# Layers h1 and h2 by 20 products (8 matmuls of 342 columns each) in place of 7 (16 of 512)

### What does this kernel compute?

```python
def _L0_attn_ref(x, Wq, Wk, Wv, Wa, ba, Wo, gamma, beta):
    residual = x
    mu = jnp.mean(x, axis=-1, keepdims=True)
    var = jnp.var(x, axis=-1, keepdims=True)
    xn = (x - mu) / jnp.sqrt(var + LN_EPS) * gamma + beta
    ...
    q, k, v = heads(xn @ Wq), heads(xn @ Wk), heads(xn @ Wv)
    alpha = jax.nn.sigmoid(heads(xn @ Wa + ba))
    k = k / jnp.maximum(jnp.linalg.norm(k, axis=-1, keepdims=True), NORM_EPS)
    def step(S, inp):
        q_t, k_t, v_t, a_t = inp
        S = a_t[..., None] * S + k_t[..., None] * v_t[..., None, :]
        return (S, jnp.einsum('bhji,bhj->bhi', S, q_t))
    _, outs = lax.scan(step, S0, (q, k, v, alpha))
    ...
    return out @ Wo + residual

def _L0_ffn_ref(x, w1_w, w1_s, w2_w, w2_s, h1_w, h1_s, h2_w, h2_s, w3_w, w3_s):
    def _tlin(x, w, s):
        return jnp.einsum('bsi,oi->bso', x, w) * s
    h = silu(_tlin(x, w1_w, w1_s)) * _tlin(x, w2_w, w2_s)
    h = jax.nn.gelu(_tlin(h, h1_w, h1_s), approximate=False)
    h = jax.nn.gelu(_tlin(h, h2_w, h2_s), approximate=False)
    return _tlin(h, w3_w, w3_s)

xn = _layernorm(x)                       # x: 8 x 2048 x 1024
x = x + _L0_attn_ref(xn, ...) + _L0_ffn_ref(xn, ...)
```

### What was edited?

In h1 and h2 the block scheme is another one. The weights of a group are a grid of 2 output chunks (c and c + 16) by 4 quarters of the input channels, the inputs a grid of 4 quarters by 3 token tiles of 342 columns (1,026; the last two columns are set to zero). The 2 x 3 output tiles come from 20 products in place of 24; each product has 8 matmuls of 342 columns. Before, the same outputs (2 chunks, 1,024 tokens) took 7 products of 16 matmuls with 512 columns. There are 16 groups in each of the two layers and two halves, 64 in all.

For each group VectorE forms 14 sums of weight blocks of 128 x 1,024, and 7 sums of partial results in PSUM. ScalarE makes 10 copies of a bank (to SBUF, or to the bank where the next products accumulate) and 6 gelus of 342 columns. The partial sums are carried through six banks, so most products wait for a copy made after an earlier one, and three products of a group (10, 2, 3) are placed among the first of the next group. Input sums (`b_sum`, 16 per layer) are made in pieces ahead, the rest while the first groups run. Weights are loaded in nine pieces of 256 KB per group into 16 slots. w3 keeps the 7-product scheme, with its input sums formed from the new layout; its ring shares the bytes of the 16 slots, and several of its loads wait for late products of the last group. Buffers of the attention part are moved to other addresses.

```diff
...
+THIRD = 342
+ROW = 3 * THIRD
...
+def scheme_order():
+    order = []
+    for g in range(N_SP):
+        first, last = g % N_PAIR == 0, g % N_PAIR == N_PAIR - 1
+        before = g > 0
+        order.append((g, "16"))
+        order += [(g - 1, "2")] * before + [(g, "20")]
+        order += [(g - 1, "10")] * before + [(g, "15")]
+        order += [(g - 1, "3")] * before + [(g, "9")]
+        order += [(g - 1, "1")] * (not first) + [(g, "13"), (g, "6"), (g, "17"), (g, "19"), (g, "8"), (g, "11")]
+        order += [(g, "1")] * last + [(g, "14"), (g, "5"), (g, "18"), (g, "4"), (g, "12"), (g, "7")]
+    return order + [(N_SP - 1, "10"), (N_SP - 1, "2"), (N_SP - 1, "3")]
+S_ORDER = scheme_order()
+S_AT = {step: n + 1 for n, step in enumerate(S_ORDER)}
+S_WEIGHT = {"16": "x1", "20": "a22", "15": "x2", "9": "x3", "6": "x7", "13": "a11", "19": "a14", "18": "x4",
+            "12": "x6", "7": "x5", "2": "x10", "17": "x8", "14": "a21", "10": "x9", "3": "a23r", "8": "x11",
+            "11": "x12", "5": "x13", "1": "a13", "4": "x14"}
+S_INPUT = {"16": "e16", "20": "b22", "15": "b12", "9": "e9", "6": "b33", "13": "b13", "19": "b42", "18": "e18",
+           "12": "b43", "7": "b23", "2": "e2", "17": "e17", "14": "b11", "10": "e10", "3": "e3", "8": "b21",
+           "11": "b41", "5": "e5", "1": "b32", "4": "b31"}
+S_BANK = {"16": 0, "20": 0, "15": 0, "9": 0, "6": 0, "13": 5, "19": 5, "18": 5, "12": 5, "7": 5, "2": 5,
+          "17": 3, "14": 3, "10": 3, "3": 3, "8": 4, "11": 4, "5": 4, "1": 2, "4": 1}
...
+            def load_a(h, g, name):
+                before, back = A_BEFORE[name][g % 2]
+                bg, s_ = g - back, A_SLOT[name][g % 2]
+                if bg >= 0:
+                    if LAST_USE[before]:
+                        gp.wait_ge(pe_s, s_count(h, bg, LAST_USE[before]))
+                    if before in READ_LAST:
+                        gp.wait_ge(ve_x, x_made(h, bg, int(READ_LAST[before][1:])))
+                elif 8 <= s_ < 12:
                     gp.wait_ge(pe_wu, w_all(h))
                     gp.wait_ge(ve_u, N_U * h + 2 * W_END)
-                elif before >= 0:
+                elif s_ < 2 or s_ >= 12:
                     gp.wait_ge(pe_u, u_all(h))
-                oc = c + (LAYER_PAIRS[st] if j in (RA21, RA22) else 0)
+                st, c = g // N_PAIR, g % N_PAIR
+                k0 = NQ * (int(name[2]) - 1)
+                gp.dma_start(out=aslot[s_][:, :],
+                             in_=layer_w[st][c + N_PAIR * (int(name[1]) - 1), :, k0:k0 + NQ, :].rearrange(
...
+                    if g == N_SP - 1:
+                        load_weights(h, 0, RA11)
+                load_a(h, N_SP - 1, "a23r")
...
+            def s_bank(h, g, name):
+                n = x_count(h, g)
+                if name == "16":
+                    if g:
+                        pe.wait_ge(ac_p, p_copied(h, g - 1, "s13"))
+                    else:
+                        pe.wait_ge(ve_u, N_U * (h + 1) - 1)
+                elif name == "20":
+                    pe.wait_ge(ac_p, p_copied(h, g, "s22"))
+                elif name == "15":
+                    pe.wait_ge(ac_p, p_copied(h, g, "s14"))
+                elif name == "9":
+                    pe.wait_ge(ac_p, p_copied(h, g, "s23"))
+                elif name == "13":
+                    pe.wait_ge(ac_p, p_copied(h, g, "t2"))
+                elif name == "17":
+                    pe.wait_ge(ac_p, p_copied(h, g, "t3"))
+                elif name == "8":
+                    pe.wait_ge(ac_p, p_copied(h, g, "t5"))
...
+            def s_product(h, g, name):
+                s_bank(h, g, name)
+                s_weight(h, g, name)
+                s_input(h, g, name)
+                w, bank = a_vec(g, S_WEIGHT[name]), tile[S_BANK[name]]
+                b = b_op(g // N_PAIR, S_INPUT[name], 0, NQ)
+                for kc in range(NQ):
+                    op = pe.matmul(bank[:, 0:THIRD], w[:, kc * 128:(kc + 1) * 128], b[:, kc, :],
+                                   start=(name == "16" and kc == 0), stop=True, skip_group_check=True)
+                op.then_inc(pe_s, 1)
...
+                for g, name in S_ORDER:
+                    s_product(h, g, name)
...
+            def b_sum(h, st, name, q=None):
+                c0, c1 = (0, NQ) if q is None else B_PIECES[q]
+                def b(of):
+                    return b_op(st, of, c0, c1)
+                def after(of):
+                    b_done(ve, h, st, of, None if of in B_LATE else q)
+                if name == "21":
+                    op = ve.tensor_tensor(b("b21"), b("b21"), b("b22"), ALU.subtract)
+                elif name == "13":
+                    op = ve.tensor_tensor(b("b13"), b("b13"), b("b23"), ALU.add)
+                elif name == "11":
+                    op = ve.tensor_tensor(b("b11"), b("b11"), b("b41"), ALU.add)
...
+            def a_sum(h, g, n):
+                def a(name):
+                    return a_vec(g, name)[:, :]
+                def made(m):
+                    ve.wait_ge(ve_x, x_made(h, g, m))
+                if n == 11:
+                    a_loaded(ve, h, g, "a12")
+                    a_loaded(ve, h, g, "a13")
+                    a_slot_free(h, g, "x11")
+                    op = ve.tensor_tensor(a("x11"), a("a12"), a("a13"), ALU.add)
+                elif n == 1:
+                    a_loaded(ve, h, g, "a22")
+                    made(11)
+                    a_slot_free(h, g, "x1")
+                    op = ve.tensor_tensor(a("x1"), a("x11"), a("a22"), ALU.add)
+                elif n == 3:
+                    a_slot_free(h, g, "x3")
+                    op = ve.tensor_tensor(a("x3"), a("a12"), a("a22"), ALU.add)
...
+            def t_pe(h, g, name):
+                ve.wait_ge(pe_s, s_count(h, g, name))
+                return tile[S_BANK[name]][:, 0:THIRD]
+            def out13(h, g):
+                T2 = t_pe(h, g, "7")
+                ve.wait_ge(ac_p, p_copied(h, g, "s13"))
+                ve.scalar_tensor_tensor(s13[:, :], T2, 0.0, s13[:, :], ALU.bypass, ALU.add).then_inc(ve_p, 1)
...
+                if st == 0 and c == 13 and name == "13":
+                    b_sum(h, 1, "13", 0)
+                if st == 0 and c == 13 and name == "11":
+                    b_sum(h, 1, "43", 0)
+                if st == 0 and c == N_PAIR - 1:
+                    if name == "20":
+                        b_sum(h, 1, "e16", 0)
+                    if name == "13":
+                        ve.wait_ge(pe_s, s_count(h, g, "9"))
+                        b_sum(h, 1, "e17", 0)
+                        ve.wait_ge(ac_c["22"], x_count(h, g - 1))
...
+                for g, name in S_ORDER:
+                    last = g == N_SP - 1
+                    if name == "16":
+                        if g:
+                            out13(h, g - 1)
+                        a_sum(h, g, 3)
+                        a_sum(h, g, 2)
+                    elif name == "20":
+                        if g:
+                            sum23(h, g - 1)
+                        a_sum(h, g, 14)
+                        a_sum(h, g, 6)
+                    elif name == "15":
+                        if g:
+                            out23(h, g - 1)
+                        a_sum(h, g, 4)
+                        a_sum(h, g, 7)
+                    elif name == "9":
+                        if g:
+                            out22(h, g - 1)
+                        a_sum(h, g, 12)
...
+                g, n = N_SP - 1, x_count(h, N_SP - 1)
+                out13(h, g)
+                sum23(h, g)
+                out23(h, g)
+                out22(h, g)
+                sums_ahead(N_P * h)
+                ve.wait_ge(ac_c["12"], n)
+                ve.wait_ge(ac_c["13"], n)
...
+            def gelu13(h, g):
+                ac.wait_ge(ve_p, p_summed(h, g, "o13"))
+                gelu(h, g, "13", s13[:, :])
...
+                for g, name in S_ORDER:
+                    n = x_count(h, g)
+                    T = bank_of(h, g, name)
+                    if name == "16":
+                        if g == 0:
+                            ac.wait_ge(ve_u, N_U * (h + 1))
+                        ac.copy(s22[g % 2][:, :], T).then_inc(ac_p, 1)
+                        if g:
+                            gelu13(h, g - 1)
+                    elif name == "20":
+                        ac.copy(s14[:, :], T).then_inc(ac_p, 1)
+                    elif name == "15":
+                        ac.copy(s23[g % 2][:, :], T).then_inc(ac_p, 1)
+                        if g:
+                            gelu23(h, g - 1)
+                    elif name == "9":
+                        if g:
+                            ac.wait_ge(ve_p, p_summed(h, g - 1, "s23"))
                         else:
-                            ac.wait_ge(ve_u, N_U * (h + 1))
+                            ac.wait_ge(ve_wo, N_W * (h + 1))
```

(122 more changed lines are left out.)

879 lines of the change are left out of this document (606 added, 273 removed), and 5 rows, old and new, of the table A_BEFORE.

### What did one profiled run look like?

How to read it: one execution, slowest core, us unless ns; L and a number is a source line. 1 busy time by engine, 2 the same in 40 slices (tenths; PEclk the granted TensorE clock), 3 DMA queues, 4 the chain that set the end, 5 groups by cost and what they waited for, 6 DMA issues and landing times.

```text
span 2377.9 us, 32205 instructions; the slowest of 8 cores (2364.9 to 2377.9 us)
## 1 busy us (share of the span) xinstructions
PE 2333.9 (98%) x11408; PEld 1064.2 (45%) x11408; DVE 970.0 (41%) x1306; ACT 700.8 (29%) x1147; POOL 276.6 (12%) x491
## 2 busy tenths in 40 slices
PE   6999999999999999999999999999999999999999
PEld 3444444444444444444444444444444444444444
DVE  5367842222253222227554687422222522222253
ACT  5786311111111111112437863111111111111110
POOL 2011310000000000000011114100000000000000
PEclk9999999999999999999999999999999999999999
DMA  7344965454545455557973559555455555555576
GB/s 153 58 76 81 178 133 88 84 88 85 92 80 92 86 89 89 89 89 151 186 114 56 82 91 180 112 86 90 81 91 87 89 89 89 89 89 84 87 135 138
DMA packets 84969, 239.15 MB, mean 101 GB/s; under 512 B 9424, under 2 KB 9552, under 8 KB 84304
## 3 DMA queue, kind: packets, MB, share of 16 engines
q0 software_dynamic: 63936, 195.06, 49.9%
q1 hardware_dynamic: 20880, 42.03, 7.4%
HBM read 415.32 MB, written 16.78 MB: 182 GB/s over the span
## 4 chain that ended last, share of the span: by engine, by line
PE 89%; DMA 4%; DVE 2%; issue 2%; ACT 1%; SPq 0%; DVEq 0%; POOL 0%; ACTq 0%; POOLq 0%
PE pX L963 41%; PE pZ L963 20%; PE pY L963 10%; PE pu L801 8%; PE pu L760 3%; PE pG L853 3%; DMA xin<-x 2%; PE pG L862 1%; DMA w2b<-w2t 1%; DMA w1b<-w1t 1%; DMA xf_t<-xf 1%; PE pH L955 0%; PE pT_x L722 0%; DVE w_sum L1098 0%; PE pG L955 0%
## 5 line engine op out<-in xcount | busy, mean ns | idle before, releaser
L963 PE MATMUL pX<-region,ring 128*128 128x512 bf16 x4608 | 1030.3, 379 | 0.0
L963 PEld LDWEIGHTS pX<-region,ring 128*128 128x128 bf16 x4608 | 450.7, 98 | 542.5
L963 PE MATMUL pZ<-region,ring 128*128 128x512 bf16 x2304 | 520.8, 379 | 0.5 <-DVE ring L1322 0.5
L963 PEld LDWEIGHTS pZ<-region,ring 128*128 128x128 bf16 x2304 | 225.3, 98 | 272.1 <-issue 0.7
L1363 DVE TENSOR_TENSOR ring<-ring,ring 128x2048 bf16<-128x2048 bf16 x72 | 88.2, 1225 | 578.6 <-PE pY L963 578.6
L963 PE MATMUL pY<-region,ring 128*128 128x512 bf16 x1152 | 260.4, 379 | 0.0
L1345 DVE TENSOR_TENSOR ring<-ring,ring 128x2048 bf16<-128x2048 bf16 x72 | 88.2, 1225 | 388.2 <-PE pX L963 388.2
L963 PEld LDWEIGHTS pY<-region,ring 128*128 128x128 bf16 x1152 | 112.7, 98 | 135.7
L634 POOL DMA_DIRECT2D ring<-h2t x128 | 67.5, 530 | 706.0 <-PE pX L963 548.8
L634 POOL DMA_DIRECT2D ring<-h1t x128 | 67.8, 532 | 658.5 <-PE pX L963 495.0
L1613 ACT ACTIVATE region<-save,cv 128x512 bf16<-128x512 f32 x64 | 46.3, 723 | 229.7 <-DVE save L1373 229.7
(11 more groups left out here) (143 smaller groups left out, 1899.1 us busy)
## 6 DMA issues: line engine op xcount, KB each, us to landing
ring<-h1t POOLq DMA_DIRECT2D x128, 512.0 KB, 6.2
ring<-h2t POOLq DMA_DIRECT2D x128, 512.0 KB, 6.1
w1b<-w1t POOLq DMA_DIRECT2D x64, 256.0 KB, 5.3
w2b<-w2t POOLq DMA_DIRECT2D x64, 256.0 KB, 6.5
ring<-w3t POOLq DMA_DIRECT2D x32, 512.0 KB, 9.7
xin<-x SPq DMA_DIRECT2D x16, 512.0 KB, 9.3
xf_t<-xf SPq DMA_DIRECT2D x32, 256.0 KB, 11.1
res<-xf_t SPq DMA_DIRECT2D x32, 256.0 KB, 9.7
```

What stands on the lines that cost most here:

```text
L963: op = pe.matmul(bank[:, :], w[:, kc * 128:(kc + 1) * 128], region[b][:, kc * 512:(kc + 1) * 512], start=(start and kc == 0), stop=True, s ...
```

### How fast was the old version?

| what | value |
|---|---|
| time, median of 3 runs | 2378.71 us (2374.21 to 2642.59) |
| profiled execution, slowest core | 2377.9 us (cores 2364.9 to 2377.9 us) |
| TensorE matmul busy (PE) | 2333.9 us, 98%, 11,408 matmuls |
| TensorE weight load busy (PEld) | 1064.2 us, 45% |
| VectorE busy (DVE) | 970.0 us, 41% |
| ScalarE busy (ACT) | 700.8 us, 29% |
| GpSimd busy (POOL) | 276.6 us, 12% |
| the chain that ended last | PE 89%, DMA 4%, DVE 2%, issue 2%, ACT 1% |

### What was predicted before the run?

The prediction took TensorE's columns to set the time: 2378.7 us less 70 for columns, plus 32 for layer edges, gives 2341, less 5 for overlap 2336 us, with a range of 2312 to 2376.

### Did it help?

New time over old: 1.0079, so slower.

The changed kernel takes 2397.57 us (median of 4 runs, 2393.53 to 2400.14) against 2379.54 us before: a ratio of 1.0079, 95% interval 1.0061 to 1.0098. The profiled execution's slowest core spans 2391.7 us; the cores lie between 2371.4 and 2391.7 us.

A forecast was written before the change was run, and what follows sets the result against it.

The forecast's parts named there:

- Steady groups keep up: Steady groups of h1 and h2: VectorE needs 13.2 us of a 22.8 us group, ScalarE's copies are shielded; little stall expected.
- A matmul of 342 columns takes 142.5 ns: h1 and h2: 10,240 such matmuls take 1,459 us by columns against 1,529 us before, 70 us less.
- No floor from weight loads: TensorE in h1 and h2: weight loads of 98 ns are shorter than the 142.5 ns matmuls, so they set no floor.
- Edges of a layer, 16 us per half: Layer ends: about 7 us at h1's start, 6 us from h1 to h2, 3 us before w3; 32 us in all.
- the first product's wait: h1's start: product 16 waits about 2.5 us for the last gate and two sums.
- the bare chain of copies: h1's start: copies stand bare with no older group to fill between, about 0.7 us four times.
- late sums in the first group of h1: h1's start: sums are late; with the first wait and the bare copies some 7 us.
- the passage from h1 to h2: Last group of h1, first of h2: input sums bring VectorE's work to about 24 us of 22.8, costing 6 us.
- w3's entry: Before w3: its weights are asked for late, costing 3 us per half.
- Taking 5 us off for overlap: Whole sum: 5 us taken off 2341 us because some of the edge stalls will overlap.
- Loads with 8 us or more ahead: Weight loads of 256 KB land in about 5.3 us, mostly with 8 us or more ahead of use; little stall expected.
- The way named for the other side: ScalarE or VectorE 0.25 us late at eight of twenty products: 64 groups 2 us longer, 2464 us; slower overall had chance 0.08.

### Why was the prediction wrong?

The kernel came out 0.8% slower, 2397.6 us, where 2336 was forecast; both the side and the size were missed. The main cause: the 70 us of TensorE columns saved were paid back at the edges of the layers, by waits of 45 us a core (27 had been put down for them) and by half clock, put at nothing: 36 us more of it, most of it at these edges, cost 13 to 18 us. Longer steps of the matmuls took another 16 us. Filling the waits with useless matmuls took the half clock out of h1 and h2 altogether and 11 us off the mean core. With the waits filled, the late sums and late loads shortened and the addresses changed, the two layers came down to 1506.6 us, 40 less than before the change, and the kernel to 2355.1 us.

Term by term, the mean core:

| term | forecast, us | measured, us |
|---|---|---|
| columns at 2.4 GHz, 7,168 x 213.3 to 10,240 x 142.5 ns | -70 | -70 |
| a constant part of each matmul, 3,072 more of them | 0 | +7.5 |
| address of the moving operand | 0 | +9 |
| waits at the edges of h1, h2 and w3 | +32, less 5 | +45 |
| waits for late loads in the steady groups | 0 | +4 (12 on the slowest core) |
| half clock, 36 us more of it | 0 | +13 to +18 |

The sum of the right column is +9 to +14, against 10.9 us between the mean cores before and after (2371.8 and 2382.7). The last row is an estimate: half of the 36 us is the most that it can cost, and 13 us follow from the 4.8 us that came back for 13.7 us of half clock when the waits at h1's start were filled. 5.6 us of the 36 lie ahead of h1 in half 0, where no edge of a layer explains them.

- **Steady groups keep up: right.** VectorE was put at 13.2 us of a 22.8 us group and works 13.4 to 13.7 of 25, its weight sums take 0.68 us and its PSUM sums 0.51, copies 0.45, all as forecast. Apart from late loads TensorE is not idle in the steady groups: 173 or 174 matmuls in 25 us. The ring of waits between copies and products holds once the older group's three products stand between.
- **A matmul of 342 columns takes 142.5 ns: the step was under-sized.** It read 118 matmuls in 25 us as 213 ns each; the start times give 215.8 for 512 columns (773.5 us for 3,584), that is 2.5 ns over the columns. At 342, on sums whose chunks all start at a multiple of 16 bytes, the step is 144.9 ns, again 2.4 over. A constant that doesn't shrink with the tile takes 7.5 us of the gain. The Trainium skill ("TensorE: Matmul & The Clock Gate", section "Wait — 56ns, not 53.3ns?") gives N / 2.4 GHz plus about 2.5 ns for back-to-back matmuls; both sizes here agree, 215.8 and 144.9.
- **No floor from weight loads: right, but the address was not thought of.** Loads of 98 ns stayed hidden behind matmuls of 342 columns. (The 52 ns that the forecast leaned on are those of 64 x 64 matmuls, which say nothing of full ones.) The formed input sums, with chunks 684 bytes apart, stepped at 147.0 ns; with chunks 688 bytes apart and products and waits as they were, 144.9, nearly all of them 144 or 145. The activations, 2,052 bytes apart, stepped at 145.1 before that edit and 145.3 after it.
- **Edges of a layer, 16 us per half: right in kind and place, too small.** Forecast and found were the first product's wait (2.5 us; measured 2.05), the bare chain of copies (0.7 us each; measured 1.05 to 1.2), late sums in the first group of h1 (in all 7 us with the two before; measured 9.5), and the passage from h1 to h2 (6; measured 6.0 per half). With VectorE's late sums cut to an eighth, 12 us of both went, so these were VectorE's; of the 15 us that stayed, 2.5 are a wait of h2's third product for another input sum, and the rest is the chain of products with a copy or sum between each two and nothing else to run. The end of h2, 1.9 us per half, was left out, and w3's entry was put at 3 us per half and took 5 on the mean core, 5.3 and 7.6 on the slowest: in half 1 VectorE stood 7.4 us waiting for weights. Taking 5 us off for overlap was wrong, as waits one after another on one engine don't overlap.
- **The clock was left out.** The forecast took the full clock of the steady stretch for all of the kernel. After the change the slowest core shows 0.50 of full for 13.7 us at the start of h1 in half 1: it fell 2 us after h1's first product had started, which had itself waited 1.9 us, and it stayed down through four more waits of about 1 us. At the entries of w3 the cores have 3.4 to 10.2 us of it. The cause is idle time, not the denser weight loads: with the waits filled the first 19.1 us of h1 held 127 matmuls at clock 1.00 instead of 68 at 0.64, with 127 weight loads in them instead of 69. The same page of the Trainium skill (section "What's actually happening") says that the gate's ratio follows how busy TensorE has been; the run with filled waits agrees, full clock throughout h1 and h2.
- **Loads with 8 us or more ahead: too tight for one of nine.** The second load of a23 could be asked for only eight products (9.3 us) ahead of use, and the weight loads of h1 land in 6.7 us by the median, not 5.3; on some cores some of them came late, mostly by 0.6 to 2.3 us. With that load cut to an eighth the waits for it were gone, 4.4 to 0.4 us a core, and the kernel took 2381.2 us. The forecast used a median where the worst of 32 counts.
- **The way named for the other side**, turns coming late in all 64 groups by 2 us, did not happen. The slowdown came from a few places.

What stays open: why half clock sets in on some cores and not on others with the same waits (at the start of h1 in half 0 two cores of eight have 13.7 us of it, in half 1 all eight have some). The activations, whose steps also depend on where a chunk starts (147.3 ns at 12 bytes past a multiple of 16, 144.2 to 144.6 elsewhere), weren't tried at another pitch. Why the start stage of half 0 grew by 8.4 us, of which the first product's wait and the half clock explain about 5, isn't known either.

### What carries over to other kernels?

A scheme that trades columns of TensorE for more and shorter products gains in its steady groups and pays at each edge, where the chain of copies stands bare and the sums for the new layer queue ahead of the short ones that the engine waits for; count each edge as waits in a row, and add the half clock that follows a string of them. Short sums that release TensorE belong ahead of long ones that are needed later; shortening the long ones took 12 us of waits away, the reordering itself wasn't tried. Give loads the worst landing time, not the median. Where a wait can't be removed, a few matmuls that nothing reads can be cheaper than the clock that it costs.

### What did the runs show of the hardware?

- The step of a matmul depends on where its moving operand lies: 342 bf16 columns in chunks 684 bytes apart step 147.0 ns on average (147 to 150 for nearly three in four), 688 bytes apart 144.9. In the changed kernel the chunks of the formed sums that start at a multiple of 16 bytes step 144.3 ns, the others 147.9. The Trainium skill ("SBUF — State Buffer", section "Operand start alignment") says that an operand must start at a multiple of its element size; both pitches keep to that, and here they differ in speed.
- Waits need not be long to lower the clock. At the start of h1 in half 1 a wait of 1.9 us, a product of 8 matmuls and part of a wait of 1.05 us stood ahead of the fall of the granted clock to 0.50, and the clock stayed there for 13.7 us, through further waits of 0.9 to 1 us. With matmuls in these waits, between products as far apart as before, there was no half clock in h1 and h2 on any core.
- A load's lateness differs by core and run for the same program: 0.4 to 12.1 us a core in one execution, up to 18.5 in another.
